# An adaptive-layernorm block on one core: experts over routed rows in counted blocks instead of over all rows

**Profile.** How to read it: one execution, slowest core, us unless ns; L and a number is a source line. 1 busy time by engine, 2 the same in 40 slices (tenths; PEclk the granted TensorE clock), 3 DMA queues, 4 the chain that set the end, 5 groups by cost and what they waited for, 6 DMA issues and landing times.

```text
span 475.6 us, 7302 instructions
## 1 busy us (share of the span) xinstructions
PE 447.3 (94%) x2208; PEld 358.7 (75%) x2208; DVE 336.0 (71%) x681; ACT 140.9 (30%) x301; POOL 132.0 (28%) x161
## 2 busy tenths in 40 slices
PE   4999998599999988995999999999999999999997
PEld 1677777486888876764778888888888888888886
DVE  6778888986335454689787787787878777876553
ACT  1735554224333331353022122202220221222110
POOL 0134444531453464234412012201220120122111
PEclk9999999999999997998999999999999999999999
DMA  7999000000200000420010110011011101100001
GB/s 289 388 387 352 1 0 0 0 1 8 83 0 0 0 0 0 140 82 17 29 45 1 44 44 22 22 44 44 3 42 44 44 1 44 44 23 38 8 23 45
DMA packets 14575, 28.52 MB, mean 60 GB/s; under 512 B 1120, under 2 KB 1376, under 8 KB 14560
## 3 DMA queue, kind: packets, MB, share of 16 engines
q1 hardware_dynamic: 14560, 28.34, 16.7%
HBM read 24.14 MB, written 4.19 MB: 60 GB/s over the span
## 4 chain that ended last, share of the span: by engine, by line
PE 77%; DVE 11%; POOL 5%; issue 3%; ACT 2%; DMA 1%; SPq 0%; POOLq 0%; DVEq 0%; ACTq 0%
PE bank L991 28%; PE bank L1120 7%; PE bank L1121 6%; PE bank L1137 5%; PE bank L1152 5%; PE bank L1146 5%; PE bank L1147 5%; PE bank L976 3%; DVE h L691 3%; PE bank L1159 3%; PE bank L1042 2%; POOL var_eps L333 2%; PE bank L1074 1%; PE bank L1127 1%; PE bank L1099 1%
## 5 line engine op out<-in xcount | busy, mean ns | idle before, releaser
L333 POOL TENSOR_SCALAR var_eps<-mean_var 128x1 f32<-128x1 f32 x32 | 17.0, 532 | 216.4 <-DVE mean_var L682 216.1
L991 PE MATMUL bank<-w_hi,hT_hi 128*128 128x512 f32 x192 | 57.4, 422 | 0.0
L1120 PE MATMUL bank<-wa_hi,hT_hi 128*128 128x512 f32 x128 | 54.5, 426 | 0.1
L991 PE MATMUL bank<-w_hi,hT_lo 128*128 128x512 f32 x192 | 52.1, 394 | 0.8 <-DVE hT_lo L696 0.8
L991 PE MATMUL bank<-w_lo,hT_hi 128*128 128x512 f32 x192 | 52.6, 396 | 0.1
L1121 PE MATMUL bank<-wa_lo,hT_hi 128*128 128x512 f32 x128 | 50.4, 394 | 0.0
L696 DVE TENSOR_TENSOR hT_lo<-bank,hT_hi 128x512 fp32r<-128x512 f32 x32 | 22.1, 690 | 39.2 <-ACT hT_hi L457 39.1
L1146 PE MATMUL bank<-wb_hi,sT_hi 128*128 128x512 f32 x120 | 46.7, 389 | 0.0
L1147 PE MATMUL bank<-wb_lo,sT_hi 128*128 128x512 f32 x120 | 46.7, 389 | 0.0
L691 DVE SCALAR_TENSOR_TENSOR h<-h,rstd,mods 128x512 f32<-128x512 f32 x32 | 33.3, 1042 | 17.0 <-POOL rstd L335 15.3
L991 PEld LDWEIGHTS bank<-w_lo,hT_hi 128*128 128x128 f32 x192 | 36.8, 192 | 8.7 <-DVE w_lo L700 0.5
(11 more groups left out here) (128 smaller groups left out, 860.3 us busy)
## 6 DMA issues: line engine op xcount, KB each, us to landing
xq<-x SPq DMA_DIRECT2D x18, 256.0 KB, 2.6
wmod_raw<-wmod SPq DMA_DIRECT2D x4, 1024.0 KB, 14.8
out<-xq SPq DMA_DIRECT2D x15, 256.0 KB, 2.0
wmod_raw<-wmod SPq DMA_DIRECT2D x4, 512.0 KB, 5.5
wo_f<-wo SPq DMA_DIRECT2D x2, 1024.0 KB, 10.2
wa_raw<-wa SPq DMA_DIRECT2D x1, 2048.0 KB, 16.6
xq<-x SPq DMA_DIRECT2D x1, 2048.0 KB, 19.1
wb_raw<-wb SPq DMA_DIRECT2D x1, 2048.0 KB, 9.1
```

Source lines behind the costliest of these rows:

```text
L333: nc.gpsimd.tensor_scalar(var_eps[:], mean_var[:, 1:2], LN_EPS, None, ALU.add).then_inc(var_ready, 1)
L991: last = mm(dst, part[:, cols(k)], w_of(k), start=(part is hi and w_of is w_hi_of and k == 0), stop=(part is passes[2][0] and w_of is pass ...
L1120: mm(up_ps[j][:], hT_hi[:, cols(k)], wa_hi[:, k, cols(j, C)], start=(k == 0), stop=False)
```

**Old kernel.**

| | before |
|---|---|
| time, median of 3 | 476.82 us |
| span of the profiled execution | 475.6 us |
| TensorE matmul busy | 447.3 us (94%) |
| VectorE busy | 336.0 us (71%) |
| ScalarE busy | 140.9 us (30%) |
| GpSimd busy | 132.0 us (28%) |
| chain that ended last, by engine | PE 77%, DVE 11%, POOL 5% |
| HBM read, written | 24.14 MB, 4.19 MB |

**Computes.**

```python
h = layernorm(x) * (1 + ca) + sa
x = x + ga * linear_attention(h, Wq, Wk, Wv, Wo)     # per batch entry
h = layernorm(x) * (1 + cb) + sb
logits = h / max(norm(h), 1e-12) @ router_w          # 512 -> 8
rw, chosen = top_k(softmax(logits), 2)
combine = one_hot(chosen) weighted by rw / sum(rw)
out = sum over e of combine[:, e, None] * (h @ Wa[e] @ Wb[e])
x = x + gb * out
```

**Modification.** The first stage keeps its work. In the second stage the experts no longer run in a tile's step. A step now ends with the choice of two experts per row; a running count per expert, kept by small matmuls, gives each of the two copies of the row a place in its expert's part of a DRAM tensor, and GpSimd scatters both copies there (514 numbers each: the row, its token number, its weight). The tiles are taken in two groups of 8. After each group VectorE makes a table of 23 blocks of 128 rows: expert, first row, how many rows count. A block is loaded, transposed, multiplied with its expert's Wa and Wb in plain float32 (expert number read into a register), weighted, and scattered by token into a second DRAM tensor with two parts per token. 21 blocks of the first group run between the steps 10 to 16, three to a step; the remaining 2 and the 23 of the second group run after the last step. Then the two parts of each tile are loaded, added, gated and added to x. The splits of Wa, Wb and the router into halves are gone, and 33.7 MB are written once into the places before use.

The core of the diff:

```diff
+            sp.dma_start(slots.rearrange("(p m r) c -> p m (r c)", p=P, r=FILL),
+                         wa_f[:].rearrange("p k n -> p (k n)")[:, 0:FILL * ROWLEN].unsqueeze(1).broadcast_to(
+                             (P, G * E * CAP // P // FILL, FILL * ROWLEN))).then_inc(filled, 16)
...
+            def load_block(s):
+                if s % BLOCKS == 0:
+                    g = s // BLOCKS
+                    sp.wait_ge(tables_ready, g + 1)
+                    for n in range(2):
+                        sp.wait_ge(scattered[n], 16 * TG * (g + 1))
+                if s >= XBLK:                       # XBLK = 3
+                    sp.wait_ge(xT_mm, s - XBLK + 1)
+                    sp.wait_ge(to_ready, s - XBLK + 1)
+                    sp.wait_ge(y_ready, s - XBLK + 1)
+                first = sp.value_load(blk_row[0:1, s:s + 1], min_val=0, max_val=G * E * CAP - P)
+                sp.dma_start(x_blk[:, s % XBLK, :], slots[bass.ds(first, P), :]).then_inc(blk_in[s % XBLK], 16)
+            def load_parts(n):
+                if n % TG == 0:
+                    in_all(sp, blk_out, BLOCKS * (n // TG + 1))
+                if n >= 3:
+                    sp.wait_ge(out_ready, n - 2)
+                for half, dst in ((0, part_0), (1, part_1)):
+                    sp.dma_start(dst[:, n % 3, :], parts_t[:, half * NT + n, :]).then_inc(part_in[n % 3], 16)
...
         # GpSimd
+            def scatter_rows(n):
+                if n == 0:
+                    pool.wait_ge(filled, 16)
+                pool.wait_ge(slot_ready, n + 1)
+                pool.wait_ge(row_ends_ready, n + 1)
+                for k in range(2):
+                    if k == 1:
+                        pool.wait_ge(row_copied, n + 1)
+                    nc.gpsimd.indirect_dma_start(
+                        out=slots[:, :], out_offset=bass.IndirectOffsetOnAxis(ap=slot[:, n % 2, k:k + 1], axis=0),
+                        in_=rows[:, n % 2, k, :], in_offset=None).then_inc(scattered[n % 2], 16)
+            def scatter_block(s):
+                pool.wait_ge(y_ready, s + 1)
+                pool.wait_ge(to_ready, s + 1)
+                nc.gpsimd.indirect_dma_start(
+                    out=parts[:, :], out_offset=bass.IndirectOffsetOnAxis(ap=blk_to[:, s:s + 1], axis=0),
+                    in_=y_blk[:, s % 3, :], in_offset=None, bounds_check=2 * TOK - 1,
+                    oob_is_err=False).then_inc(blk_out[s % 3], 16)
...
         # ScalarE
+            def copy_xT(s):
+                act.wait_ge(xT_mm, s + 1)
+                wait(act, up_mm, s - 1)
+                nc.scalar.activation(xT_blk[:, s % 2, :], xT_ps[:], ACT.Copy).then_inc(xT_ready, 1)
+            def weigh_y(s):
+                act.wait_ge(y_mm, s + 1)
+                if s >= 3:
+                    act.wait_ge(blk_out[s % 3], 16 * (s // 3))
+                nc.scalar.activation(y_blk[:, s % 3, :], y_ps[:], ACT.Copy,
+                                     scale=x_blk[:, s % XBLK, C + 1:C + 2]).then_inc(y_ready, 1)
+            def block_slot(s):
+                copy_up(s)
+                if (s + 1) % BLOCKS:
+                    copy_xT(s + 1)
+                if s % BLOCKS:
+                    weigh_y(s - 1)
...
         # VectorE
+            def step(i):
+                batch = SLOT_BATCHES.get(i, ())
+                for s in batch[0:1]:
+                    block_slot(s)
+                if i >= 1:
+                    choose(i - 1)
+                if i < NT:
+                    add_attention(i)
+                if i >= 1:
+                    end_rows(i - 1)
+                for s in batch[1:2]:
+                    block_slot(s)
+                if i < NT:
+                    statistics(NT + i, xq[:, i, :])
+                    if i + 1 < NT:
+                        rest_of_qz(i + 1)
+                    modulate_2(i)
+                if i >= 1:
+                    find_slots(i - 1)
+                for s in batch[2:3]:
+                    block_slot(s)
+                if i + 2 < NT:
+                    normalise_q(i + 2)
+                if i and i % TG == 0:
+                    make_tables(i // TG - 1)
...
         # TensorE
-            def experts_up(i, midway=None):
...
-            def experts_down(n, midway=None):
...
+            def block_up(s, e):
+                pe.wait_ge(xT_ready, s + 1)
+                wait(pe, up_ready, s)
+                for k in range(KC):
+                    last = mm(up_ps[:, cols(0)], xT_blk[:, s % 2, cols(k)], wa_f[:, k, bass.ds(e * R, R)],
+                              start=(k == 0), stop=(k == KC - 1))
+                last.then_inc(up_mm, 1)
+            def block_down(s, e):
+                pe.wait_ge(upT_ready, s + 1)
+                wait(pe, y_ready, s)
+                mm(y_ps[:], upT_blk[:, s % 2, :], wb_f[:, bass.ds(e * C, C)], start=True, stop=True).then_inc(y_mm, 1)
+            def expert_of(s):
+                return pe.value_load(blk_expert[0:1, s:s + 1], min_val=0, max_val=E - 1)
+            def block_slot(s):
+                block_up(s, expert_of(s))
+                if (s + 1) % BLOCKS:
+                    transpose_block(s + 1)
+                transpose_up(s)
+                if s % BLOCKS:
+                    block_down(s - 1, expert_of(s - 1))
```

More of the change, by code:

```diff
@@ L118, in adaln_block @@
     gate_sign = at("gate_sign", [P, C], F32, STAGE_AT + 10 * ROW)
-    qzT_hi, qzT_lo = stage("qzT_hi", 3, F32R), stage("qzT_lo", 4, F32R)
-    s_sb = stage("s_sb", 7, rows=NB)
+    qzT_hi = [stage(f"qzT_hi{n}", 3 + 2 * n, F32R) for n in range(2)]
+    qzT_lo = [stage(f"qzT_lo{n}", 4 + 2 * n, F32R) for n in range(2)]
+    TAB_AT = STAGE_AT + 7 * ROW
+    ex_le = at("ex_le", [P, BLOCKS, E], F32, TAB_AT)
+    ex_start = at("ex_start", [P, BLOCKS, E], F32, TAB_AT + 768)
+    ex_own = at("ex_own", [P, BLOCKS, E], F32, TAB_AT + 2 * 768)
+    ex_more = at("ex_more", [P, E, E], F32, TAB_AT + 3 * 768)
     q_ksum = at("q_ksum", [P, C], F32, MODS_AT + (SA * B + 0) * ROW)
@@ L159, in adaln_block @@
     inv_norm = small("inv_norm", [P, 1])
-    logit_lo = small("logit_lo", [P, E])
     logits = small("logits", [P, E])
@@ L167, in adaln_block @@
     ratio_1 = small("ratio_1", [P, 1])
[L168 to L171, removed]
+    before_it = small("before_it", [P, P])
+    counting = small("counting", [P, 32], U32)
+    count_f = small("count_f", [P, 32])
+    steps_128 = small("steps_128", [P, E])
+    row_no = small("row_no", [P, 1])
+    base_u = small("base_u", [P, G * E], U32)
+    base_row = small("base_row", [P, G, E])
+    cum_init = small("cum_init", [P, G, E])
+    token_no = small("token_no", [P, 2, NT], U32)
+    own = small("own", [P, 2, E])
+    own_sum = small("own_sum", [P, E])
+    cum = small("cum", [P, E])
+    picked = small("picked", [P, 2, E])
+    slot = small("slot", [P, 2, 2], U32)
+    slot_f = small("slot_f", [P, 2])
+    ex_count = small("ex_count", [P, E])
+    ex_blocks = small("ex_blocks", [P, E])
+    ex_end = small("ex_end", [P, E])
+    blk_expert_f = small("blk_expert_f", [P, BLOCKS])
+    blk_first = small("blk_first", [P, BLOCKS])
+    blk_off = small("blk_off", [P, BLOCKS])
+    blk_row_f = small("blk_row_f", [P, BLOCKS])
+    blk_left = small("blk_left", [P, BLOCKS])
+    blk_expert = small("blk_expert", [P, NBLK], U32)
+    blk_row = small("blk_row", [P, NBLK], U32)
+    blk_mask = small("blk_mask", [P, NBLK], U32)
+    blk_to = small("blk_to", [P, NBLK], U32)
+    slots = nc.dram_tensor("slots", [G * E * CAP, ROWLEN], F32, kind="Internal").ap()
+    parts = nc.dram_tensor("parts", [2 * TOK, C], F32, kind="Internal").ap()
+    parts_t = parts.rearrange("(n p) c -> p n c", p=P)
     with ExitStack() as ctx:
@@ L253, in f32, with rounds, in_all @@
             return t.bitcast(F32)
-        LOGITS = 2 * P
+        ROUTE_CONSTS = 10
         CONSTANTS = 7 + P // DH + E
-        TOP2 = 10
+        TABLE = 15
+        SLOT_BATCHES = {10: (0, 1, 2), 11: (3, 4, 5), 12: (6, 7, 8), 13: (9, 10, 11), 14: (12, 13, 14), 15: (15, 16, 17),
+                        16: (18, 19, 20)}
+        REST = range(21, BLOCKS)
+        def rounds(s, n):
+            return 16 * (s // n + 1)
+        def in_all(eng, sems, upto):
+            for r, s in enumerate(sems):
+                n = len(range(r, upto, len(sems)))
+                if n:
+                    eng.wait_ge(s, 16 * n)
         block = ctx.enter_context(nc.Block())
@@ L306, in _ @@
-            LAG = 4
-            with sp.Fori(1, LAG) as n:
+            sp.dma_start(wb_f[:].rearrange("p (e c) -> p e c", c=C), wb.rearrange("e r c -> r e c")).then_inc(wb_in, 16)
+            for n in range(1, 11):
                 reload_x(n)
[L309 to L317, removed]
@@ L318, in _ @@
-            sp.wait_ge(out_done, 16 * (NT + 1))
+            for s in range(2):
+                load_block(s)
+            for i in range(10, 17):
+                if i + 1 < NT:
+                    reload_x(i + 1)
+                for s in SLOT_BATCHES[i]:
```

(240 more changed lines are left out.)

387 lines of the change are left out of this document (182 added, 205 removed).

**Outcome.** Change in run time: +51.0%.

| | before | after |
|---|---|---|
| time, median | 477.04 us (4 runs, 476.0 to 477.36) | 719.63 us (4 runs, 715.51 to 725.22) |
| span of the profiled execution | 475.6 us | 714.7 us (its own time 716.44 us) |
| TensorE matmul busy | 447.3 us (94%) | 490.8 us (69%) |
| VectorE busy | 336.0 us (71%) | 307.7 us (43%) |
| ScalarE busy | 140.9 us (30%) | 194.4 us (27%) |

The ratio of the times is 1.5103, with a 95% interval of 1.503 to 1.5176: the kernel takes half as long again.

A forecast was written before the change was run, and what follows sets the result against it. Serial VectorE steps and a load-bound block loop set the time: ten steps end near 365 us, steps 10 to 16 near 490, then 8, 145 and 20 us, about 660; allowing overlap, 650 us, range 560 to 740.

The forecast's parts named there:

- The steps do not shorten: Second stage, step without experts: a serial list, 10.5 us of VectorE work plus 3 us of waiting, 13.5 us a step.
- The slot is a loop with the load in it: Blocks, three buffers: load of block s waits until block s-3 is weighted; one slot takes together about 6 us.
- The remaining 25 slots with the second table: After the steps: last scatters and table about 8 us, then 24 slots of 6 us, another 145 us.
- the steps with blocks: Steps 10 to 16, three slots each: 18 to 20 us a step, from near 365 us to near 490 us.
- The last tiles: End of the kernel: loading, adding and storing the last eight tiles takes some 20 us.
- The start of the second stage: Kernel before: sixteen steps of some 15 us fill about 250 us, so the second stage begins near 226 us.
- the 14.46 us: Kernel before, second stage: time between two points of neighbouring steps, taken as support for a step of some 15 us.
- The strongest way to the other side: Slots of 2 us, steps of 8 us: blocks hide among steps, ending near 460 us; chance of faster 0.04.

**Why the prediction was right, and where its terms were off.**

The forecast was 650 us, slower, within 560 to 740 us; the kernel took 719.63 us. The main cause of the 242.6 us is that the experts' work, which had run inside the steps on a full TensorE, now runs as 46 blocks one behind another, each a round of a serial loop through SyncE, a transfer from DRAM, TensorE and ScalarE. Without the blocks the kernel took 450.42 us, so they cost 269.2 us; what the experts' leaving the steps freed was 26.7 us. The largest piece of the blocks' cost is the wait for the load: with six buffers instead of three, loads five blocks ahead and the same work, the time fell to 606.69 us, by 112.9 us.

- **The steps do not shorten (right; both terms were off, and the sum near by luck).** It was foreseen that a step without experts is a serial walk rather than a TensorE-bound one, at 13.5 us: 10.5 us of VectorE's work and 3 us of waiting for the router's product and the attention. It is 14.2 to 15.3 us. VectorE's work is 8.1 us, of which 7.4 us lie on the path; the waiting is 6.8 to 8.0 us, for the transposes of q (1.1 us), the router's product (1.5 us) and the attention's twelve products (4.2 to 5.3 us). Of that waiting, 2.5 to 3.7 us are the clock: TensorE, busy 60% of that stretch, was granted 0.63 of full. With extra products to fill its waits it ran at 0.96, the same three groups took 4.3 us and a step mostly 11.7 us. The rest may be no necessity: TensorE's list has the attention of a tile behind the transposes of the next tile's q, which wait for the end of VectorE's list, and the attention does not need them. No run changed this order, so what it would give is not shown.
- **The slot is a loop with the load in it (right; its size was too small).** With three buffers a block's load waits until the block three before it has been weighted. Forecast: about 6 us. Measured: 7.0 to 8.0 us, mostly some 7.4 us. Term by term: load 2.87 us in one slot of the profile against 2.6, the way to its issue with the register read 0.8 against 0.6, transposes of the block mostly 1.1 us against 0.5, the product down 1.7 to 2.1 us against 0.4 to 1.2, the weighting 0.69 us against 0.6. The two terms on TensorE are what was mis-sized, both because they were priced at the full clock: with extra products in the waits and the clock at 0.99 they took 0.7 and 1.1 us, and a slot about 6.5 us. The remaining 25 slots with the second table took 178.5 us against 153 us, the steps with blocks 150.2 us against some 125 us.
- **The last tiles (too small by nearly half).** Some 20 us were set down for the last eight tiles; it took 37.2 us. The parts have three buffers, but in SyncE's list the load of a tile's parts stands behind the store of the tile two before it, so only two tiles are under way at a time. The chain shows about 6.6 us per two tiles: a load of 3.0 us, an addition of 1.3 us on GpSimd, two operations of 0.7 us on VectorE, the store's issue, then the next load.
- **The start of the second stage (wrong, the other way).** It was put near 226 us, from sixteen steps of some 15 us counted back from the end. The first attention product starts at 205.8 us. The old step was 16.34 us long in the steady stretch; the 14.46 us that the forecast rested on were two points inside neighbouring steps, not one period. These 20 us hid a part of the other errors.
- **The strongest way to the other side** was that loads run far enough ahead for slots of 2 us under steps of 8 us. With loads five blocks ahead slots were 3.3 us at best, and with the clock restored steps were mostly 11.7 us; both together gave 583.28 us, so this way, as far as six buffers and the extra products go, does not lead below the time before.

What stays open is what remains with both, 106.5 us above the kernel before: no run moved more blocks under the steps, changed the order of TensorE's list, or changed one of the products in the 3.3 us of a slot whose load has landed (2.8 us of them are TensorE's).

**What to carry to other kernels.**

Fewer products need not be worth anything by themselves: price the serial loop that takes their place, from one buffer's release to its next, with the transfer in it, and multiply by the number of rounds. Buffers must cover the whole life of a block (load, two slots of work, the last read of its weight), and here three did not; three more were worth 112.9 us, a smaller part of it through the clock. A buffer alone does not make a load early: it must also stand early enough in its engine's list, which the loads of the parts did not. "DMA: Bandwidth & Descriptors" of the Trainium skill (section "Rules for kernel authors") says to issue a transfer early and wait for it late, so that its fixed cost overlaps; the run with six buffers agrees, with 98.0 us for 25 slots instead of 178.5 us, though the fixed cost was not measured apart from the rest of the transfer.

**What the runs showed of the hardware that was not expected.**

- A change that takes work off TensorE can slow what is left on it. In the ten steps without blocks its busy time was 86.65 of 143.8 us and the granted clock 0.63 of full, so it ran mostly at the lower of its two levels, 1.2 GHz; the attention's twelve products took 2.8 us at the full clock and up to 5.33 us there. Eighteen products a step whose results nobody reads raised the clock to 0.96 and shortened the ten steps by 24 us. The page "TensorE: Matmul & The Clock Gate" of the Trainium skill (section "Loop structure matters more than you think") warns that matmuls between waits for transfers run cold; the slots agree (0.71 with the load waited for, 0.99 with six buffers), and the steps show the same with waits for VectorE.
- A write of 32,896 KB, 86.6 us long, beside the first stage's products left no delay that shows: that stage's last products ran until about 205 us with it and, in the kernel before, without it. The changed kernel also no longer splits the experts' weights in that stage, and no run left out the write alone.
